# Weight quantization: both products with the scales moved to GpSimd, scales made one tile ahead, and the second FFN input quantized after the MLP's sums

**Trace summary.** One profiled execution on the slowest core, in us unless ns is written; L12 is line 12 of the kernel. 1 busy time (PEld: TensorE's weight loads), 2 busy tenths in 40 slices (PEclk: granted clock), 3 DMA queues, 4 the chain that ended last, 5 costly groups with the idle time before them and its releaser, 6 DMA issues.

```text
span 2538.0 us, 28413 instructions; the slowest of 8 cores (2507.5 to 2538.0 us)
## 1 busy us (share of the span) xinstructions
PE 2053.5 (81%) x9436; PEld 850.8 (34%) x9436; DVE 1709.9 (67%) x2545; ACT 691.7 (27%) x955; POOL 250.9 (10%) x445
## 2 busy tenths in 40 slices
PE   2888797499597989569999999699978888575777
PEld 1333243244243434224444444344322222222333
DVE  1678875566888888758778888534455666354765
ACT  0452322171120303011111112100078888101112
POOL 2211021002111111000000000100032222200000
PEclk9898898799798989888889999899989999887989
DMA  9975258539344353992112111560020000731001
GB/s 169 171 132 102 49 119 166 106 51 231 101 133 153 100 184 97 234 174 44 40 40 40 40 40 40 93 109 1 1 34 1 1 1 1 133 75 25 33 34 67
DMA packets 296401, 213.44 MB, mean 84 GB/s; under 512 B 242882, under 2 KB 243138, under 8 KB 294722
## 3 DMA queue, kind: packets, MB, share of 16 engines
q1 hardware_dynamic: 260546, 108.83, 19.9%
q0 software_dynamic: 35712, 102.79, 19.0%
HBM read 174.36 MB, written 38.27 MB: 84 GB/s over the span
## 4 chain that ended last, share of the span: by engine, by line
DVE 36%; PE 34%; issue 8%; SPq 7%; ACT 7%; DMA 5%; another core or an unknown queue 2%; DVEq 1%; POOL 1%; ACTq 0%; POOLq 0%
PE ps L272 29%; ACT BIG L648 5%; DVE BST L733 4%; SPq L1241 3%; DVE QSC L720 2%; DVE QG L701 2%; PE ps L483 2%; DVE QSC L722 2%; DMA ROT<-x2scr 2%; SPq L1213 2%; DVE BIG L1054 2%; DVE QSC L711 1%; DVE QSC L714 1%; DVE XST L709 1%
## 5 line engine op out<-in xcount | busy, mean ns | idle before, releaser
L272 PE MATMUL ps<-BIG 128*128 128x512 f16 x5568 | 1296.4, 395 | 301.3 <-DMA BIG<-BIG 70.4
L272 PEld LDWEIGHTS ps<-BIG 128*128 128x128 f16 x5568 | 554.7, 101 | 1022.1 <-issue 494.6
L648 ACT ACTIVATE BIG<-ps 128x1024 f16<-128x1024 f32 (+1 forms) x320 | 261.7, 932 | 56.7 <-PE ps L467 56.2
L393 PE MATMUL ps<-BIG 128*128 128x512 f16 x1024 | 232.8, 388 | 45.6 <-DMA BIG<-w2scr 41.0
L483 PE MATMUL ps<-BIG 128*128 128x512 f16 (+3 forms) x640 | 181.2, 366 | 36.2 <-POOL BIG L1195 18.4
L615 ACT ACTIVATE BIG<-ps,b_s 128x512 f16<-128x512 f32 x128 | 87.5, 687 | 355.7 <-PE ps L272 355.1
L272 PE MATMUL ps<-BIG,KVN 128*128 128x512 f16 (+1 forms) x768 | 167.1, 380 | 18.5 <-DVE bct L971 12.1
L393 PEld LDWEIGHTS ps<-BIG 128*128 128x128 f16 x1024 | 100.6, 100 | 176.2 <-issue 66.0
L467 PE MATMUL ps<-BIG 64*128 64x512 f16 (+3 forms) x640 | 118.9, 363 | 14.1 <-ACT BIG L648 11.7
L546 ACT ACTIVATE BST<-BST,EPSC 128x1 f32<-128x1 f32 x96 | 28.2, 293 | 348.6 <-DVE BST L753 159.6
L272 PEld LDWEIGHTS ps<-BIG,KVN 128*128 128x128 f16 x768 | 77.1, 102 | 109.3 <-issue 56.3
(11 more groups left out here) (169 smaller groups left out, 1971.5 us busy)
## 6 DMA issues: line engine op xcount, KB each, us to landing
BIG<-w2scr SPq DMA_DIRECT2D x128, 256.0 KB, 4.5
wgoA<-QSC POOLq DMA_DIRECT2D x44, 256.0 KB, 2.9
BIG<-x POOLq DMA_DIRECT2D x32, 256.0 KB, 14.2
w2scr<-W POOLq DMA_DIRECT2D x32, 256.0 KB, 6.5
BIG<-W POOLq DMA_DIRECT2D x8, 1024.0 KB, 32.1
y<-BIG SPq DMA_DIRECT2D x16, 512.0 KB, 2.7
XST<-w_gate POOLq DMA_DIRECT2D x12, 512.0 KB, 10.1
XST<-w_up POOLq DMA_DIRECT2D x11, 512.0 KB, 5.4
```

Of the source, the lines that this page charges most:

```text
L272: last = h.matmul(bank, lhs[j], rhs[j][b], start=(j == 0), stop=(j == n - 1 and extra is None))
L393: last = h.matmul(DB[j][half], blk(G3, k2, 512, j * 128, j * 128 + 128), blk(WAB, k2 % 8, 1024, half * 512, half * 512 + 512), start=(k2 = ...
L648: h.activation(prob(n)[:, :, q0:512], PSW[n % 2][:, :].rearrange("p (h c) -> p h c", c=512)[:, :, q0:512], AF.Exp).then_inc(*ac.inc("attn" ...
```

**Timings so far.**

- time, median of 3 runs: 2540.19 us (2536.24 to 2547.67)
- profiled execution: 2539.52 us, span of its slowest core 2538.0 us
- spans of the cores: 2507.5 to 2538.0 us
- PE (matmul) busy: 2053.5 us, 81%
- DVE (VectorE) busy: 1709.9 us, 67%
- ACT (ScalarE) busy: 691.7 us, 27%
- POOL (GpSimd) busy: 250.9 us, 10%
- chain that ended last: DVE 36%, PE 34%, issue 8%, SP's queue 7%, ACT 7%, DMA 5%

**Task.**

```python
def fp4_quant_dequant(x):
    xb = x.reshape(shape[:-1] + (shape[-1] // BLOCK, BLOCK))     # BLOCK = 16
    scale = jnp.max(jnp.abs(xb), axis=-1, keepdims=True) / 6.0
    scale = jnp.maximum(scale, jnp.float32(1e-12))
    xn = xb / scale
    idx = jnp.searchsorted(_MID, jnp.abs(xn))
    q = _GRID[idx] * jnp.sign(xn) * scale
    return q.reshape(shape)
def fp4_linear(x, w):
    return jnp.einsum('bsk,nk->bsn', fp4_quant_dequant(x), fp4_quant_dequant(w))
...
gate = fp4_linear(x, w_gate)           # w_gate, w_up: 2816 x 1024
y = fp4_linear(x, w_up)
h = jax.nn.silu(gate) * y
return fp4_linear(h, w_down)           # w_down: 1024 x 2816
...
x = _layernorm(x + _L0_attn_ref(x, ...), axis=-1)
x = _layernorm(x + _L0_ffn_ref(x, ...), axis=-1)
```

**Change tried.** GpSimd now does both products with the scales; VectorE keeps the three scale instructions and the four of rounding. VectorE makes the scales of tile k+1 before it rounds tile k (except at tiles 9, 10, 11 and 19, which make their own). From tile 11 on the quantized result lies in the two BCT buffers, so two stores may be open. The second FFN input is quantized after the last chunk's sums and statistics.

```diff
+        def scaled_ahead(k):
+            return k < 68 and k - 1 not in (8, 9, 10, 18)
+        def scale_at(k):
+            return (192, 256) if k % 2 else (64, 128)
+        def result_of(k):
+            return QSC[:, 2048:3072] if k < 11 else BCT[k % 2]
...
+            def weight_scales(k):
+                w = WQT[k][5]
+                ng, (s, r) = w // 16, scale_at(k)
+                e.wait_ge(qw_ld[staging(k)].at(k))
+                after()
+                h.tensor_reduce(QG[:, 0:ng], WST[staging(k)][:, 0:w].rearrange("p (g c) -> p g c", c=16), axis=AX.X,
+                                op=ALU.max, apply_absolute_value=True).then_inc(*dv.inc())
+                after()
+                if k >= 2:
+                    e.wait_ge(pl.at("result", k - 2))
+                h.tensor_scalar(QG[:, s:s + ng], QG[:, 0:ng], 6e-12, 1.0 / 6.0, op0=ALU.max, op1=ALU.mult
+                                ).then_inc(*dv.inc())
+                after()
+                h.reciprocal(QG[:, r:r + ng], QG[:, s:s + ng]).then_inc(*dv.inc("scales", k))
...
             def weight_tiles(tiles):
                 for k in tiles:
...
-                    h.tensor_tensor(grp(x), grp(x), spread(128), op=ALU.mult).then_inc(*dv.inc())
+                    if k == 0 or not scaled_ahead(k):
+                        weight_scales(k)
+                    if scaled_ahead(k + 1):
+                        weight_scales(k + 1)
+                    e.wait_ge(pl.at("scaled", k))
...
                     if k:
+                        e.wait_ge(pl.at("result", k - 1))
+                    if 0 < k < 12:
                         e.wait_ge(qw_st[(k - 1) % 2].at(k - 1))
-                    h.tensor_tensor(q, x, mag, op=ALU.subtract).then_inc(*dv.inc("wx", k))
-                    after()
-                    h.tensor_tensor(grp(q), grp(q), spread(64), op=ALU.mult).then_inc(*dv.inc("wq", k))
+                    h.tensor_tensor(QSC[:, 2048:2048 + w], x, mag, op=ALU.subtract).then_inc(*dv.inc("wx", k))
...
                 if tc == QC - 1:
                     quant_input(0)
-                    quant_input(1)
...
                 for j in range(4):
                     spread_of("mlp", tc * 4 + j, blk(G2, tc * 4 + j, D))
+            quant_input(1)
...
+            def weight_tile_scaled(k):
...
+                e.wait_ge(dv.at("scales", k))
+                h.tensor_tensor(x, x, QG[:, r:r + w // 16].unsqueeze(2).broadcast_to([128, w // 16, 16]), op=ALU.mult
+                                ).then_inc(*pl.inc("scaled", k))
             def weight_tile_out(k):
...
-                e.wait_ge(dv.at("wq", k))
+                if k == 0 or not scaled_ahead(k):
+                    weight_tile_scaled(k)
+                if scaled_ahead(k + 1):
+                    weight_tile_scaled(k + 1)
+                e.wait_ge(dv.at("wx", k))
+                if k == 11:
+                    e.wait_ge(dv.at("v", TT - 1))
+                if k >= 13:
+                    e.wait_ge(qw_st[k % 2].at(k - 2))
+                h.tensor_tensor(result_of(k)[:, 0:w].rearrange("p (g c) -> p g c", c=16),
+                                QSC[:, 2048:2048 + w].rearrange("p (g c) -> p g c", c=16),
+                                QG[:, s:s + w // 16].unsqueeze(2).broadcast_to([128, w // 16, 16]), op=ALU.mult
+                                ).then_inc(*pl.inc("result", k))
+                e.wait_ge(pl.at("result", k))
+                h.dma_start(out=dst[dt * 128:(dt + 1) * 128, c:c + w], in_=result_of(k)[:, 0:w]
                             ).then_inc(*qw_st[k % 2].inc(k))
```

More of the change, by code:

```diff
@@ L125, in build_core_program @@
         QSC = sb("QSC", [128, 3072], F16)
-        QG = sb("QG", [128, 192], F32)
+        QG = sb("QG", [128, 320], F32)
         BR = sb("BR", [1, 2112], F16)
-        DUM = sb("DUM", [128, 512], F16)
+        DUM = sb("DUM", [1, 400], F16)
         KVN = sb("KVN", [128, 8 * 128], F16)
@@ L688, in weight_tiles @@
                     w = WQT[k][5]
-                    ng = w // 16
                     x = WST[staging(k)][:, 0:w]
                     mag = QSC[:, 0:2 * w].bitcast(F32)
[L692 to L699, removed]
-                    after()
[L701 to L708, removed]
-                    h.tensor_tensor(grp(x), grp(x), spread(128), op=ALU.mult).then_inc(*dv.inc())
+                    if k == 0 or not scaled_ahead(k):
[3 more added lines that the diff above has]
+                    e.wait_ge(pl.at("scaled", k))
                     after()
@@ L1105, in weight_tile_in @@
                             ).then_inc(*qw_ld[staging(k)].inc(k))
+            def weight_tile_scaled(k):
+                w = WQT[k][5]
+                r = scale_at(k)[1]
+                x = WST[staging(k)][:, 0:w].rearrange("p (g c) -> p g c", c=16)
+                e.wait_ge(dv.at("scales", k))
+                h.tensor_tensor(x, x, QG[:, r:r + w // 16].unsqueeze(2).broadcast_to([128, w // 16, 16]), op=ALU.mult
+                                ).then_inc(*pl.inc("scaled", k))
             def weight_tile_out(k):
                 src, t, dst, dt, c, w = WQT[k]
-                e.wait_ge(dv.at("wq", k))
-                h.dma_start(out=dst[dt * 128:(dt + 1) * 128, c:c + w], in_=QSC[:, 2048:2048 + w]
+                s = scale_at(k)[0]
+                if k == 0 or not scaled_ahead(k):
[13 more added lines that the diff above has]
+                h.dma_start(out=dst[dt * 128:(dt + 1) * 128, c:c + w], in_=result_of(k)[:, 0:w]
                             ).then_inc(*qw_st[k % 2].inc(k))
```

**Forecast.** The prediction took VectorE, quantizing 13 weight tiles per chunk, to bound the MLP. With each tile's load newly exposed, its chunk terms gave 2540 + 245 = 2785 us, range 2690 to 2855.

**After the run.** The kernel now needs 14.4% more time.

The changed kernel took 2913.15 us (median of 4 runs, 2898.2 to 2990.28), the kernel before 2542.53 us (4 runs): 1.1437 times as long, 95% interval 1.1372 to 1.1501. The profiled execution took 2924.18 us with a span of 2922.6 us.

What follows compares the result with a forecast made beforehand.

Steps and rivals of the forecast that it cites:

- a loop of 15.7 us a tile: MLP weight tile: 2.7 product, about 0.9 handshakes and store issue, 5.4 load, 2.3 scales, 4.4 rounding; narrow tiles about 13.
- 80 and 75 us more: MLP, second and third chunk: about 80 and 75 us longer, from the next tile's load being exposed on every tile.
- the MLP's 5.4 us: Next weight tile's load, from issue to landing: 5.4 us, hidden before the change and exposed on every tile after it.
- the stages ahead of the MLP: Projections and key features: the projections may win or lose 10 us; the key features had no term in the sum.
- may win or lose 10: Projections, ahead of the MLP: 10 us gained or lost, no net term in the sum.
- not 30: MLP's last chunk: loses about 30 us, since VectorE had 34.49 us idle there in front of the second input.
- not 60: MLP's first chunk: about 60 us longer, with 10 tiles that were already waiting on loads.
- The rival that did not come: Next load always there: VectorE needs 6.7 us a tile, 2.5 less on about 40 tiles, 2440 us; faster 0.03.
- The estimate of 2.7 us: GpSimd's product on 1024 columns: 2.7 us, estimated from a mask product of 0.670 us for 256 columns.

**Why the prediction was right in direction and too small.**

**The main cause.** The kernel lost 14.4% because the scales of tile k+1 are made before tile k is rounded, while only two staging buffers exist. The load of the next tile can't start until the tile in its buffer is rounded, and VectorE now needs that load at once instead of one tile later. VectorE's waits for loads before the scales rose from 62.9 to 541.0 us, and a tile of the MLP went from 9.2 to 15.9 us. With a third staging buffer the changed kernel took 1.0118 times the time before. With the scales in their old place it took 1.0172 times, and with both products back on VectorE but the scales still ahead 1.1139 times. The first two runs take most of the loss away while GpSimd keeps both products, the third keeps most of it without them.

**Right: slower, by an exposed load.** The prediction summed a loop of 15.7 us a tile; five tiles in a row of the first chunk took 15.3 to 15.9 us, those of the second and third 14.2 to 18.2. It foresaw 80 and 75 us more for the second and third chunk of the MLP; they lost 78 and 77. The match of the sum is in part luck, for its single terms were off and nearly cancelled: the load landed in 4.2 us, not 5.4, the second product took 1.93 us, not 2.7, but one rounding instruction took 2.23 us instead of 0.69.

**Wrong: the size.** 2785 us with a range to 2855 were forecast, 2913 measured. The step that failed is the sum over the stages: the exposed load was priced at the MLP's 5.4 us everywhere, and the stages ahead of the MLP were put at nothing. They lost 97 of the 140 us that the forecast lacks.

- The projections "may win or lose 10" and lost 43 us on the profiled cores (32 to 46 us core by core). Their tiles lie far apart, but their loads queue behind those of the projections' weights, which GpSimd's queue carries as well. Before, each had one more tile of time to land, and VectorE waited for no load in the projections. Waits of VectorE's reduction that opens the scales (L703) in 60 to 370 us of the kernel after, the projections, and then in 370 to 560 us, the key features (us in total, times, longest):

```profile
DVE QG L703 <- DMA ROT<-w_gate: 20.7, 1, 20.7
DVE QG L703 <- DMA XST<-w_gate: 20.1, 2, 12.5
```

```profile
DVE QG L703 <- DMA XST<-w_gate: 68.4, 3, 53.3
DVE QG L703 <- DMA ROT<-w_gate: 28.5, 3, 10.5
```

- The key features were left out of the sum and lost 54 us: the second pair of rows adds up to 96.9 us of waits for loads, where the kernel before had 43.3. There GpSimd's queue also carries the casts of the MLP's second weight and the loads of its first.
- The last chunk lost 60 us, not 30. Two of its loads, issued beside the transposes of the gate and up weights on SyncE's queue, took 19 us; the chain that ended last has them (start, us):

```profile
1359.43 19.06 DMA ROT<-w_down
...
1424.51 19.02 DMA XST<-w_down
```

  These two are some 30 us above the usual 4.2 us. Two other loads beside the same transposes took 6.59 and 6.71 us, so why these two took so long stays open. Before, a load had 9 us to hide in and only 1.1 us showed in that chunk.
- The first chunk lost 84 us, not 60. Four of its loads stood behind reloads of the layer's input in GpSimd's queue, one group of reloads ahead of each, and VectorE waited 13.5 to 18.6 us for them, where it had waited up to 7.5 us before. One of the four, by the timelines of GpSimd and of VectorE:

```profile
705.85 2.14 POOL L1176 DMA_DIRECT2D BIG<-x  x4
708.25 0.53 POOL L1120 DMA_DIRECT2D XST<-w_up  x1 [0.26 <-issue]
```

```profile
721.03 1.22 DVE L703 TENSOR_REDUCE QG<-XST 128x64 f32<-128x1024 f32 x1 [18.61 <-DMA XST<-w_up]
```

  About 10 us are the profiled core's own. From the first attended tile to the first sums it took 280.5 us, and core 5 took 281.1 us, while the six others took 267.4 to 271.9. In the stretch from 580 to 665 us the granted clock was 0.81 on these two cores, between the levels of 1.2 and 2.4 GHz, and 0.98 to 1.00 on the six; TensorE of the profiled core was busy 83.95 of these 85 us, after 125.89 busy us of the 190 from 370 to 560 us. Why the two cores were lower stays open.
- After the sums the profiled cores won 11 us, for which nothing was counted. This is no gain of the change: before, the profiled core was core 5, after, core 4, and with each core compared with itself six of the eight lost 8 to 16 us there.

Together 43 + 54 + 24 + 30 - 11 is 140 us, the difference between the 245 us forecast and the 385 us between the two profiled spans. With each core compared with itself the median losses are 39 us in the projections, 48 in the key features, 76, 78, 78 and 51 in the four chunks and 9 after them; the stages ahead of the MLP stay the largest part of what the forecast lacks.

**The rival that did not come.** With every load there in time, 2440 us were reckoned, from 2.5 us less on VectorE a tile. With the third buffer the MLP's loads were there, its second and third chunk took 134.5 and 130.5 us against 135.0 and 129.7 before, and the kernel still took 1.0118 times the time before. So this estimate was wrong too. A VectorE tensor_scalar that runs into a GpSimd product is held until some 0.55 us after the product's end: 2.53 us for 0.69, with another 0.85 us of waiting for GpSimd's result. What leaves VectorE comes back as holds and waits: in the second chunk it was busy 113.2 us instead of 120.6, and waited for the difference.

The Trainium skill, page "SBUF — State Buffer", section "Who interferes with whom", says that VectorE and GpSimd share one pair of ports. A VectorE instruction in a two-port mode, which tensor_scalar can enter, contends for it: whichever engine issues first keeps the pair for its whole instruction while the other is blocked. A tensor_reduce, it says, never contends on trn2. The traces agree in the main: in the changed kernel a tensor_scalar that began 0.75 us into GpSimd's product ended 0.55 us after it, and with no scales ahead the reduction ran beside a product at its usual 1.22 us. But with the third buffer a tensor_scalar that began 0.56 us before the product was held too, 3.07 us; whether GpSimd's load issue ahead of that product held it is not shown. The Trainium skill, page "Perfetto Trace Analysis", section "Optimizing Scalar/DVE Operations", warns that moving work between these two might not help. The run with the third buffer agrees, at 1.0118 times the time before.

**The second input** moved behind the sums is no part of the loss: alone it measured 1.0027 times the time before, interval 0.9998 to 1.0056.

**What to carry to other kernels.**

Making a small first step one tile ahead makes the loop need its load one tile earlier, so count the staging buffers: two hide a load only while each tile's work is done before the next tile is touched. Price an exposed load stage by stage, by what else is in the queue there, and not by its median: here 4.2 us as a rule in the MLP, but 19 us twice in its last chunk. Before work is moved from VectorE to GpSimd, ask which VectorE instructions will run beside it, since the held ones may give the gain back.

**What the runs showed of the hardware.**

- A VectorE tensor_scalar of 0.69 us (128x1024 f32) took 2.23 to 3.07 us beside a GpSimd product, and one of 64 columns 0.76 us for 0.20. A tensor_reduce of the same tile stayed at 1.22 us. The hold works the other way too: the product took 1.95 us alone and 2.43 us where VectorE's tensor_scalar had started just before it.
- GpSimd's product with a broadcast scale took 1.93 us for 1024 columns in f16 and 1.95 us in f32, VectorE's 1.22 to 1.23 us. The estimate of 2.7 us, scaled up from a 256-column product of 0.67 us, was too high: the time is not in proportion to the columns.
